# A mixture-of-experts kernel whose first stage hands rows over by halves of a pair, closes its first tile by a rule and starts its expert tiles in a new order

**Profiler page.** One profiled execution on the slowest core, in us unless ns is written; L12 is line 12 of the kernel. 1 busy time (PEld: TensorE's weight loads), 2 busy tenths in 40 slices (PEclk: granted clock), 3 DMA queues, 4 the chain that ended last, 5 costly groups with the idle time before them and its releaser, 6 DMA issues.

```text
span 563.2 us, 12338 instructions
## 1 busy us (share of the span) xinstructions
PE 503.6 (89%) x3417; PEld 469.4 (83%) x3418; DVE 346.1 (61%) x884; ACT 269.7 (48%) x573; POOL 296.3 (53%) x276
## 2 busy tenths in 40 slices
PE   0485767898699999999999999999999999999993
PEld 0484756798699999989999999999999999999992
DVE  4978788887445375466645565555736563755651
ACT  4788968234333534535344444545353445344431
POOL 3114678788422676387347732775268525743233
PEclk9999999999899999999999999999999999999997
DMA  4896544356832207406431452237222632042213
GB/s 119 259 349 203 184 163 129 105 184 193 253 54 40 41 22 208 57 19 178 84 47 29 148 115 38 38 101 150 50 38 56 178 66 40 22 59 33 27 19 40
DMA packets 41745, 58.25 MB, mean 103 GB/s; under 512 B 5504, under 2 KB 35328, under 8 KB 41568
## 3 DMA queue, kind: packets, MB, share of 16 engines
q0 software_dynamic: 18208, 35.27, 27.5%
q1 hardware_dynamic: 23168, 22.38, 13.4%
q10 hardware_dynamic: 320, 0.04, 0.0%
HBM read 32.40 MB, written 25.28 MB: 102 GB/s over the span
## 4 chain that ended last, share of the span: by engine, by line
PE 56%; POOL 10%; issue 8%; DVE 5%; ACT 5%; DMA 2%; ACTq 1%; DVEq 1%; SPq 0%; POOLq 0%
PE ps L1230 25%; PE ps L1267 19%; PE ps L1269 10%; POOL sent_rows L482 8%; POOL wts L528 3%; PE ps L1212 2%; DVE hid_hi L1041 2%; ACT hid L688 1%; DVE y_raw L1064 1%; DVE y_raw L1067 1%; DMA sent_rows<-rows,slot_u 1%; DMA got<-sent_rows 1%; ACT wts L718 1%; ACT h_t L597 1%; ACT z L585 1%
## 5 line engine op out<-in xcount | busy, mean ns | idle before, releaser
L1230 PE MATMUL ps<-hin_hi,wts 128*128 128x256 f32 x1184 | 220.4, 284 | 3.2 <-issue 1.7
L1267 PE MATMUL ps<-wts,hid_hi 128*128 x592 | 211.8, 398 | 0.5 <-DVE y_raw L1067 0.5
L515 POOL DMA_INDIRECT out_dram<-y,dest x74 | 117.9, 1593 | 164.4 <-ACT y L707 143.9
L1230 PEld LDWEIGHTS ps<-hin_hi,wts 128*128 128x128 f32 x1184 | 185.6, 190 | 4.3 <-issue 3.7
L1230 PE MATMUL ps<-hin_lo,wts 128*128 128x256 f32 x592 | 166.8, 282 | 0.0
L1269 PE MATMUL ps<-wts,hid_lo 128*128 x592 | 166.4, 281 | 0.0
L688 ACT ACTIVATE hid<-ps,b 128x256 f32<-128x256 f32 x296 | 113.5, 489 | 71.3 <-DVE dest L1018 59.8
L1267 PEld LDWEIGHTS ps<-wts,hid_hi 128*128 128x128 f32 x592 | 112.0, 189 | 26.5 <-issue 0.8
L1230 PEld LDWEIGHTS ps<-hin_lo,wts 128*128 128x128 f32 x592 | 112.6, 190 | 0.0
L707 ACT ACTIVATE y<-y_raw,gate 128x256 f32<-128x256 f32 x74 | 37.8, 510 | 155.8 <-DVE y_raw L1067 155.8
L1269 PEld LDWEIGHTS ps<-wts,hid_lo 128*128 128x128 f32 x592 | 112.2, 189 | 0.0
(11 more groups left out here) (181 smaller groups left out, 369.6 us busy)
## 6 DMA issues: line engine op xcount, KB each, us to landing
stage<-in_L_cond_exp_w_dram POOLq DMA_DIRECT2D x14, 1024.0 KB
got<-sent_rows SPq DMA_DIRECT2D x37, 265.0 KB, 3.2
xin<-in_x_dram SPq DMA_DIRECT2D x8, 512.0 KB, 5.6
out_dram<-xr SPq DMA_DIRECT2D x8, 512.0 KB, 3.6
sent_rows<-pad_rows SPq DMA_DIRECT2D x9, 265.0 KB, 4.2
out_dram<-y,dest POOLq DMA_INDIRECT x74, 3.9
hid<-in_L_cond_exp_w_dram POOLq DMA_DIRECT2D x1, 1024.0 KB, 8.3
first_w<-in_L_cond_exp_w_dram POOLq DMA_DIRECT2D x1, 1024.0 KB, 10.4
```

The costliest lines, as they stand in the source:

```text
L515: nc.gpsimd.indirect_dma_start(out=out, out_offset=bass.IndirectOffsetOnAxis(ap=dest[:, i, r:r + 1], axis=0), in_=y[:, i % 2, r, :], in_of ...
L1230: last = nc.tensor.matmul(hid_ps[:, k // 2, (k % 2) * ET:(k % 2 + 1) * ET], wts[:, off:off + P], part[:, i, tokens], start=(c == 0 and w = ...
L1267: nc.tensor.matmul(y_ps[r], hid_hi[:, i, tokens], w_sides[:, bass.ds(slot, 1), :, cols], start=(k == 0), stop=(k == FC - 1), skip_group_ch ...
```

**Starting point.**

| what | before |
|---|---|
| time, median of 3 runs | 564.96 us (564.5 to 565.06) |
| the profiled execution | 564.91 us, its span 563.2 us |
| TensorE matmul busy | 503.6 us, 89% of the span |
| TensorE weight load busy | 469.4 us, 83% |
| VectorE busy | 346.1 us, 61% |
| GpSimd busy | 296.3 us, 53% |
| ScalarE busy | 269.7 us, 48% |
| tiles loaded (`got<-sent_rows`) | 37 |
| TensorE busy from 0 to 100 us | 59.01 us |
| TensorE busy from 140 to 150 us | 7.49 us |

**Computes.**

```python
mu, var = x.mean(-1, keepdims=True), x.var(-1, keepdims=True)
h = (x - mu) * rsqrt(var + 1e-5) * ln_g + ln_b
h_norm = (h - h.mean(1, keepdims=True)) * rsqrt(h.var(1, keepdims=True) + 1e-8)
h = h_norm * gamma[:, None, :] + beta[:, None, :]         # gamma, beta from the subject
h_flat = h.reshape(-1, 256)                               # 4096 tokens
probs = softmax(h_flat @ router_w)                        # 8 experts
gates, idx = top_k(probs, 2); gates = gates / gates.sum(-1, keepdims=True)
hid = relu(einsum('nd,edf->nef', h_flat, exp_w1) + exp_b1)   # 256 -> 1024
eout = einsum('nef,efd->ned', hid, exp_w2) + exp_b2          # 1024 -> 256
out = x + einsum('ned,ne->nd', eout, combine)                # combine holds the gates
```

**Modification.** In the first stage the semaphores `normed`, `turned` and `h_ready` count halves of a pair (one sequence) and no longer pairs, and the last quarter of the next pair's products on ScalarE comes behind the inverse roots of this pair. The first 256 slots of expert 0 are filled with padding rows in advance, and after the first group the expert's counter is raised to at least 256, so that tile 0 is closed then and is loaded as soon as the first group's rows have landed. If fewer rows than 256 are there, the tile keeps padding, and the largest number of tiles is one higher. Tile 0 is turned ahead of the last pair's logits. The last group's ranks and tile 1's turn stand inside tile 0's first layer. SyncE reads the base rows of tiles 1 to 4 before it waits for the last scatters. The load of expert 2's weights is issued after tile 4 has landed. Steps 2 to 5 have their own orders on ScalarE, VectorE and TensorE.

```diff
-CAP = N + ET
+CAP = N + 2 * ET
 ROW = D + E + 1
-MAXT = N * TOPK // ET + E - 1
+MAXT = N * TOPK // ET + E
...
-EARLY = (4, 4, 2, 1)
+EARLY = {1: 4, 2: 2, 3: 1}
...
+LOOPED = MAXT - (MAXT - SURE + 1) % UNROLL
+assert (SURE - 1 - PEEL) % UNROLL == 0
...
+                if n == 1:
+                    sp.wait_ge(pad_ready, 2)
+                    sp.dma_start(sent_tile(0), pad_rows[:]).then_inc(first_padded, 16)
                 if n == 2:
-                    sp.wait_ge(pad_ready, 2)
                     sp.dma_start(sent_tile(E * CAP), pad_rows[:]).then_inc(pads_fixed, 16)
...
+            for n in GROUPS[0]:
+                sp.wait_ge(rows_sent[n], 16 * TOPK * PT)
+            load_tile(0, 0)
...
             sp.wait_ge(pad_idx, 1)
-            for e in range(E):
-                if e == E // 2:
-                    load_early(1)
-                row = sp.value_load(pad_at[0:1, e:e + 1], min_val=e * CAP, max_val=e * CAP + N)
-                sp.dma_start(sent_tile(row), pad_rows[:]).then_inc(pads_in, 16)
+            for e in range(E // 2):
+                pad_tail(e)
+            load_early(1)
+            for e in range(E // 2, E):
+                pad_tail(e)
+            sp.wait_ge(table_ready, 1)
+            bases = [base_of(j) for j in range(1, 2 + len(EARLY))]
+            sp.wait_ge(hin_t, 1)
+            sp.wait_ge(meta, 1)
             sp.wait_ge(pads_in, 16 * E)
             sp.wait_ge(pads_fixed, 32)
             for q in range(RB):
                 sp.wait_ge(rows_sent[q], 16 * TOPK * PT * (PAIRS // RB))
-            with sp.If(is_full(0) < 1):
-                load_tile(0, 0)
-            sp.wait_ge(table_ready, 1)
-            for j in range(1, len(EARLY)):
-                with sp.If(is_full(j) < 1):
-                    load_tile(j, sp.value_load(table[0:1, T_BASE, j:j + 1], min_val=0, max_val=E * CAP))
+            for j in EARLY:
+                with sp.If(filled[j] < 1):
+                    load_tile(j, bases[j - 1])
+            load_tile(0, bases[-1])
             def step(s, u, sure):
-                if not exists(s, 0) or not later(s, len(EARLY)):
+                if not exists(s, 0) or not later(s, len(EARLY) + 2):
...
+                if g == 0:
+                    pool.wait_ge(first_padded, 16)
...
-            pool.wait_ge(w_ready, 2)
-            load_expert(2)
...
+                    if isinstance(t, int) and t == 0:
+                        pool.wait_ge(w_ready, 2)
+                        pool.wait_ge(got_in[0], 2 * 16)
+                        load_expert(2)
...
-            def products(n, j):
-                if j == 0:
+            def products(n, j, halves=(0, 1)):
+                if j == 0 and 0 in halves:
                     act.wait_ge(x_in[n % 2], 16 * (n // 2 + 1))
                     if n >= 2:
-                        act.wait_ge(turned, n - 1)
+                        act.wait_ge(turned, 2 * (n - 1))
                     if n >= 3:
                         act.wait_ge(x_out[n % 3], 16 * (n // 3))
-                        act.wait_ge(normed, n - 2)
+                        act.wait_ge(normed, 2 * (n - 2))
...
-                for a in range(2):
+                for a in halves:
                     last = nc.scalar.mul(dst[:, :, a, :], src[:, :, a, :], cs[:, a, b:b + 1])
                     if n >= 1:
                         last = nc.scalar.mul(side[:, :, a, :], src[:, :, a, :], sn[:, a, b:b + 1])
-                last.then_inc(scaled, 1)
+                if 1 in halves:
+                    last.then_inc(scaled, 1)
...
-                last.then_inc(normed, 1)
+                    if i % 2 == 1:
+                        last.then_inc(normed, 1)
...
-                last.then_inc(h_ready, 1)
+                    last.then_inc(h_ready, 1)
...
                     products(n + 1, 0)
-                    products(n + 1, 1)
+                    products(n + 1, 1, halves=(0,))
                 inverse_roots(n)
+                if n + 1 < PAIRS:
+                    products(n + 1, 1, halves=(1,))
...
+                if at(s, 2, 3):
+                    evict()
+                    round_rows()
+                    scale_out()
+                elif at(s, 4):
+                    evict()
+                    scale_out()
+                    round_rows()
+                elif at(s, 5):
+                    scale_out()
+                    round_rows()
+                    evict()
+                else:
+                    round_rows()
+                    evict()
+                    if exists(s, 2):
+                        scale_out()
+            inverse_roots(PAIRS)
+            apply_norm(PAIRS - 1)
+            fill_rows(PAIRS - 2)
+            step(0, 0, True)
+            fill_rows(PAIRS - 1)
+            gate_exp(len(GROUPS) - 1)
+            tile_loop(act, step, first=1)
...
+            def time_stats(n, j):
+                dve.wait_ge(turned, 2 * n + (j + 1))
+                for c in range(DC):
+                    last = nc.vector.bn_stats(st_t[:, j * DC + c, :], zt_ps[n % 2][:, j, c * S:(c + 1) * S])
...
+                if g == 0:
+                    link(nc.vector.tensor_scalar(carry[:, 0:1], carry[:, 0:1], float(ET), None, ALU.max))
...
-                link(time_stats(n - 1))
+                link(time_stats(n - 1, 0))
                 token_moments()
+                link(time_stats(n - 1, 1))
...
-            route(len(GROUPS) - 1)
-            early_full(1)
...
+                            if at(s, 1, 2, 3):
+                                load_meta(s, i, u % UNROLL, False)
...
+                if at(s, 1):
+                    low_rows()
+                    split_hid()
+                    dve.wait_ge(w_high, 2)
+                    low_first(slice(2 * WE, 2 * WE + DC * FF), stage[:, 0:DC * FF])
+                    low_first(slice(2 * WE + DC * FF, 3 * WE), stage[:, DC * FF:WE]).then_inc(w_ready, 1)
+                elif at(s, 3):
+                    split_hid()
+                    low_rows()
+                    sum_out()
+                elif at(s, 4):
+                    split_hid()
+                    sum_out()
+                    low_rows()
+                elif at(s, 5):
+                    sum_out()
+                    low_rows()
+                    split_hid()
+                else:
+                    low_rows()
+                    split_hid()
+                    if exists(s, 2):
+                        sum_out()
             step(0, 0, True)
...
             tile_meta(0, 0, 0, 0, False)
+            route(len(GROUPS) - 1)
+            early_full(1)
+            dve.wait_ge(slots_ready, len(GROUPS))
+            nc.vector.tensor_copy(pad_at[:], carry[0:1, :]).then_inc(pad_idx, 1)
...
-                pe.wait_ge(normed, n + 1)
                 if n >= 2:
-                    pe.wait_ge(h_ready, n - 1)
+                    pe.wait_ge(h_ready, 2 * (n - 1))
                 for i in range(PT):
+                    if i % 2 == 0:
+                        pe.wait_ge(normed, 2 * n + (i // 2 + 1))
                     for c in range(DC):
                         q = c * S + (i % 2) * P
                         last = nc.tensor.transpose(zt_ps[n % 2][:, i // 2, q:q + P], z[:, n % 2, i, c * P:(c + 1) * P],
                                                    ident[:])
-                last.then_inc(turned, 1)
+                    if i % 2 == 1:
+                        last.then_inc(turned, 1)
...
+                    if i % 2 == 0:
+                        pe.wait_ge(h_ready, 2 * n + (i // 2 + 1))
...
-            logits_and_back(PAIRS - 1)
-            rank(len(GROUPS) - 1)
...
+                                if k == 1 and behind_first is not None:
+                                    behind_first()
+                                if k == 4 and ahead_of_fifth is not None:
+                                    ahead_of_fifth()
...
+                            def last_rank():
+                                rank(len(GROUPS) - 1)
+                            def next_rows():
+                                pe.wait_ge(rows_filled, PAIRS)
+                                turn_rows()
+                            first_layer(0, w_ready, 1, behind_first=last_rank, ahead_of_fifth=next_rows)
...
+                            if between is not None and r == 0:
+                                between()
...
+                if at(s, 1):
+                    first()
+                elif at(s, 2, 3):
+                    first()
+                    second(between=turn_rows)
+                elif at(s, 4):
+                    first()
+                    second()
+                    turn_rows()
+                elif at(s, 5):
+                    second()
+                    turn_rows()
+                    first()
+                else:
+                    turn_rows()
+                    first()
+                    if exists(s, 2):
+                        second()
+            step(0, 0, True)
+            logits_and_back(PAIRS - 1)
```

(79 more changed lines are left out.)

**Estimate beforehand.** TensorE was taken as the bound, gapless from 140.5 (tile 3 at 132 plus 8.5 us) instead of 151.8: 11.3 us, less 1 us for VectorE's queue and guarded steps, gives 10.3 us and 554.6 us, range 551.0 to 559.5.

**Effect.** Run time went down by 1.8%.

The kernel after takes 555.2 us (median of 4 runs, 554.16 to 555.51) against 565.01 us for the kernel before: ratio 0.9824, 95% interval 0.9807 to 0.9841, so 1.8% faster. The profiled execution took 554.16 us, its span is 552.6 us. 37 tiles are loaded in either kernel, so the rule for tile 0 made no extra tile.

What follows compares the result with a forecast made beforehand.

Steps and rivals of the forecast that it cites:

- TensorE sets the end and its work does not change: From 150 us on TensorE, busy 387.38 of 390 us, sets the end; only the moment it becomes gapless can move.
- Tile 0's first layer starts near 99: Start of TensorE's tile matmuls: from 108.29 to near 103.5 by reordering, then some 99 with halves.
- their bound: First stage's handing over by halves: under 1 us saved a pair, 3 to 5 us over the stage.
- The scatters end about 3 us earlier: Scatters start 1 to 2 us earlier and lose the 1.66 us hole between two groups, so all end about 3 us earlier.
- Base rows read in advance and weights held back take out 3 to 4 us: Ahead of tile 4's load, issued at 147.39 before: some 3 to 4 us go, so tile 4 lands near 144.
- The wait for tile 4 goes: TensorE, doing tile 2's second layer first, no longer waits for tile 4, which lands near 144.
- Tile 3's landing is the new limit: Tile 3, turned at 135.59 before, becomes the limit at about 132 with earlier scatters.
- the 1 us taken off: Deduction from the 11.3 us gain for VectorE's longer queue ahead of tile 1 and extra guarded steps at the end.
- TensorE at 140.5: Tile 3 at 132 plus about 8.5 us of extra owed layers gives 140.5 where 151.8 stood: 11.3 us.
- The rival, a 38th tile: Expert 0 under 256 rows after the first group; padding adds a tile, about 12 us, time about 566.7; slower given 0.05.

**Why the prediction was right, and which of its steps were not.**

The forecast was 554.6 us (551.0 to 559.5), the measurement 555.2. The time came out right, but the step that named the limit did not, and it is partly luck that the errors nearly cancel.

The main cause of the gain: **TensorE becomes gapless about 10 us earlier, since the first stage hands its rows over earlier and the new order of the steps keeps the tiles' landings from taking that back.** The state that before was reached at 151.80, behind tile 4's landing, is reached at 141.86. Two parts of the change are each worth about 5 us on top of the rest. With everything but the first stage's halves the kernel took 559.93 us; with everything but the new order of steps 2 to 5 it took 560.67; with all of it 555.2; with none of it 565.01. The halves bring little by themselves: put alone into the kernel before they gave 562.88 us beside 564.8, a ratio whose interval includes 1.

- **TensorE sets the end and its work does not change: right.** It is busy 387.38 of the 390 us from 150 to 540 before and 389.67 after, and 503.6 against 501.8 us in all.
- **Tile 0's first layer starts near 99: right.** It starts at 98.02, before at 108.29. Turning tile 0 early and moving the ranks were to bring it to 103.5, the halves 3 to 5 us more. With whole pairs put back it started at 103.45, so the halves are worth 5.43 us here, a little above their bound.
- **The scatters end about 3 us earlier: mis-sized.** The second group's first scatter starts 2.77 us earlier (68.08 for 70.85), the last one 2.01 us earlier (136.59 for 138.60).
- **Base rows read in advance and weights held back take out 3 to 4 us: right in sum.** Tile 4's load is issued 6.55 us earlier (140.84 for 147.39), where the two steps together were to bring 6 to 7, and the tile has landed by 145.49, forecast near 144. Before, SyncE issued the load 4.12 us behind the last landing (143.27 to 147.39), with reads of flags and of the base row in between, and these now stand ahead of its wait. No run took the early reads or the held-back weights away alone. With the reads back where they were the tile would by these figures land near 149.6 (145.49 + 4.12, an estimate), 2.1 us after its turn at 147.50.
- **The wait for tile 4 goes: right.** 4.31 us of idle time that ended at 151.80 are gone; the tile is turned at 147.50, behind tile 2's second layer. With the old order of the steps back, waits for tiles come back (3.11 us at tile 3) and the time is 5.5 us longer.
- **Tile 3's landing is the new limit: wrong.** The prediction said that it would come last, at 132, and took 1 us off for VectorE's longer queue. Tile 3 was turned at 132.44 with no idle time ahead of it. What comes last is VectorE's queue: the last routing and the table of tiles end at 108.71, tile 1's rows are split behind them, and TensorE stands idle for 4.56 us until 110.66. With about 4 us of work added to that queue the wait became 8.69 us and the time 559.33, 4.1 us more. That TensorE, held up there, reached tile 3's turn just when the prediction had the tile land is luck.
- **A term that was left out: the clock.** The granted clock fell behind both long waits. Before, behind tile 4's wait, a turn and a second layer took 8.60 us (151.80 to 160.40); the same two take 6.08 after (147.50 to 153.58). So that wait cost 4.31 + 2.52 us. After, tile 1's first layer, behind its wait, took 7.25 us (110.66 to 117.91) and tile 2's 5.64 (124.00 to 129.64), so the new wait cost 4.56 + 1.61. Not every wait has such a price: before, tile 2's first layer came behind one of 1.72 us and took 5.71 (129.88 to 135.59).
- **The end: mis-sized.** The extra guarded steps, in which nothing is real, were inside the 1 us taken off. The tail, from the issue of the last add to the end of the span, grew by 1.65 us (6.95 to 8.60); with room for 39 tiles and not 40, so one such step fewer, it was 7.09 us, and the single run took 552.25.
- **Why the sum held all the same.** It had TensorE at 140.5 owing what it owed at 151.80 before, 11.3 us ahead. TensorE was there at 141.86: 0.44 us were lost up to tile 3's turn (132.44 for 132) and 0.92 behind it (9.42 us for 8.5), so it was 9.94 us ahead. The 2.52 us that the kernel before went on to lose at the slower clock make that 12.46, and the last matmul ends 12.24 us earlier. The tail takes back 1.65, which leaves the 10.6 us of the spans. The forecast was 10.3. It left out the 2.52 us, and against them stand 1.36 us of lateness (0.44 + 0.92), 0.22 lost later, and the 0.65 by which the tail alone went beyond the 1 us taken off for queue and tail together: the errors nearly cancel.
- **The rival, a 38th tile: did not happen.** 37 tiles are loaded in both, so expert 0's padding made no tile more with these inputs.

The granted clock by stretch, with the third number from the end the mean granted clock (1.00 is 2.4 GHz, 0.50 is 1.2 GHz), first of the kernel before, around tile 4's wait:

```profile
149.00:150.00 1.00, 0.00 (x0) 0.00 (x0) 0.97 (x2) 0.00 (x0) 0.00 (x0) 1.00 1.03 241
150.00:151.00 1.00, 0.00 (x0) 0.00 (x0) 0.36 (x1) 0.00 (x0) 0.00 (x0) 0.66 0.99 280
...
154.00:155.00 1.00, 1.00 (x5) 0.90 (x4) 0.26 (x1) 0.00 (x0) 1.00 (x1) 0.50 0.98 119
```

and of the kernel after, around tile 1's:

```profile
109.00:110.00 1.00, 0.00 (x0) 0.00 (x0) 0.43 (x1) 0.00 (x0) 0.85 (x1) 1.00 0.37 136
110.00:111.00 1.00, 0.34 (x1) 0.37 (x2) 0.97 (x4) 0.00 (x0) 0.84 (x1) 0.78 0.37 136
111.00:112.00 1.00, 1.00 (x6) 1.00 (x6) 0.96 (x2) 0.00 (x0) 0.69 (x2) 0.50 0.32 119
...
114.00:115.00 1.00, 1.00 (x10) 1.00 (x10) 1.00 (x2) 0.52 (x2) 0.99 (x1) 1.00 0.05 17
```

TensorE is busy in all of 111 to 112, of 114 to 115 and of 154 to 155, so the busy share does not show the loss; the instruction counts do (6 matmuls a microsecond at 0.50, 10 at 1.00). The Trainium skill (TensorE: Matmul & The Clock Gate, "What's actually happening") says that a monitor of recent activity lets the array run at either of two rates, 1.2 or 2.4 GHz; by that, the traces here agree, with 0.50 behind each of these waits and 1.00 again later.

What stays open: how much would be won if VectorE's queue were shorter. The wait of 4.56 us and the 1.61 us behind it are there to be had, but tile 3's load was issued at 129.09 and its DMA took about 3.1 us, so its landing near 132.2 lies close behind, and no kernel with a shorter queue was run. Nor was the new order put alone into the kernel before, so how much of its 5 us needs the earlier loads is not shown.

**What to carry to other kernels.**

When several engines reach a pipeline's start by different ways (computed rows, loads, a table), making one way shorter pays only if the consumer does not then wait for the others: here the same edit was worth 4.7 us on top of the rest of the change and could not be told from nothing by itself. List every way with its arrival time before and after, the one that "only computes a small table" too, and look for the one that will come last once the visible wait is gone. Price a wait of TensorE like the two here (4.31 and 4.56 us) at more than its length: the slower clock behind them cost 2.52 and 1.61 us more.

**What the runs showed of the hardware.**

Scatters that GpSimd issues take longer where VectorE runs a large subtraction in SBUF at the same time. The usual one takes 0.97 us. In the kernel after, the timeline of VectorE and then that of GpSimd:

```profile
93.94 2.29 DVE L987 TENSOR_TENSOR wts<-first_w,wts 128x2048 fp32r<-128x2048 f32 x1
...
95.17 1.90 POOL L502 DMA_INDIRECT sent_rows<-rows,slot_u  x1 [0.30 <-issue]
97.37 0.97 POOL L502 DMA_INDIRECT sent_rows<-rows,slot_u  x1 [0.30 <-issue]
```

The kernel before shows the same: a scatter of 1.90 us at 99.16 beside such a subtraction at 97.93. From the second group's first scatter to the end of the last, the 48 scatters took 68.72 us before (70.85 to 139.57) and 69.48 after (68.08 to 137.56), so 0.76 of the 2.77 us by which they started earlier were given back. In both kernels large splits of VectorE fall among the scatters; no run took them away, so that they are the cause is argued from their lying side by side and not shown. The second group's first scatter takes 1.88 us in both kernels with no such subtraction beside it, so they are not the only thing that lengthens one. The Trainium skill (SBUF — State Buffer, "SBUF: two separate sides") says that VectorE and GpSimd share a pair of ports, which an instruction of VectorE with two inputs in SBUF holds to its end against an operation of GpSimd that reads SBUF. These subtractions have two inputs in SBUF and a scatter takes its slots from there (`slot_u`); the 1.90 us beside 0.97 agree with it, but no run here shows that the ports are the reason.

One guarded step more behind the tile loop, in which nothing is real, cost about 1.5 us at the end of the kernel (a tail of 8.60 us, against 7.09 in the one run without that step).
